# Values first, then queries and keys in rounds of seven block products woven into attention, in a one-core decoder layer

### What does this kernel compute?

```python
q = (x @ wq.T); k = (x @ wk.T); v = (x @ wv.T)         # x: (8, 256, 512), by heads of 128
s = einsum('bhgnd,bhmd->bhgnm', qg, k) / sqrt(128)     # mask: j <= i and i - j < 64
o = einsum('bhgnm,bhmd->bhgnd', softmax(s), v)
x = layernorm(x + o @ wo.T)                            # wo: (512, 4096)
Wg, Wu, Wd = (NF4_CODE[q] * absmax per block of 64)    # 1792 x 512, 1792 x 512, 512 x 1792
x = layernorm(x + (silu(x @ Wg.T) * (x @ Wu.T)) @ Wd.T)
```

### What was edited?

The values of all tokens are projected first, in 512-column matmuls with the tokens as the stationary factor, and stored in DRAM in split form. The queries and keys come from 40 rounds. A round treats a pair of 128-feature tiles for 1024 tokens as a 2x2 by 2x2 block product (blocks of 128 features x 256 inputs and 256 inputs x 512 tokens) with seven block products, each of them 2 x 3 matmuls of 512 columns; the sums of blocks are made ahead on GpSimd, for the tokens once (a second time for the second half of the tokens), for the weights per round. Products use two PSUM banks ("ababaab"); ACT copies bank a out three times a round, DVE adds or copies four results, and these are stored in DRAM (`qk_scr`), from which each attention step loads its five tiles. The first 32 products run before the attention steps; the rest are woven in, 4 or 5 to a step, in steps 0 to 56. A step is still one group and one sequence, but the order is by half of the sequences, then group, then sequence. The feed-forward weights now come in 84 chunks of 256 columns: 11 are expanded during the values, 5 during the first 32 products, and 68 in the feed-forward stage, three to a step. GpSimd now makes the low parts of queries, keys, `wo` and the hidden values.

```diff
-    def project(dst, unit, col, b, last_sem, by_halves=False):
-        for k in range(KT):
-            for n, (s, m) in enumerate(PASSES):
-                mm = nc.tensor.matmul(dst, w_parts[:, s, unit, k, col:col + P],
-                                      x_parts[:, m, k, bass.ds(b * N, N)], ...)
+    def values(j):
+        pe.wait_ge(xv_lo, j + 1)
+        for vh in range(2):
+            i = 2 * j + vh
+            if i >= 6:
+                pe.wait_ge(v_lo, i - 5)
+            for k in range(KT):
...
+                for n, (s, m) in enumerate(PASSES):
+                    mm = nc.tensor.matmul(bank[2 + i % 6], xv[:, j % 3, s, k, :], wv[:, vh, m, k, :], ...)
+    def product(p):
+        r, slot = divmod(p, SLOTS)                     # SLOTS = 7
+        pe.wait_ge(*wc_lo_counts(r, slot))
+        pe.wait_ge(xc_lo, 2 * SLOTS + (slot + 1 if r > SWITCH else 0))
+        if slot == 0 and r > 0:
+            pe.wait_ge(c21_done, r)
+        if slot == 1 and r > 0:
+            pe.wait_ge(c_added, 3 * r)
+        if slot in (2, 4, 5):
+            pe.wait_ge(s_copied, 3 * r + (2, 4, 5).index(slot) + 1)
+        if slot in (3, 6):
+            pe.wait_ge(c_added, 3 * r + (3, 6).index(slot) + 1)
+        to = W_BANK[BANK_OF[slot]]                     # "ababaab"
+        for k in range(2):
+            for n, (s, m) in enumerate(PASSES):
+                mm = nc.tensor.matmul(to, wc[:, slot, s, k, :], xc[:, slot, m, k, :],
+                                      start=(slot in (0, 1, 3) and k == 0 and n == 0), ...)
+        mm.then_inc(product_done, 1)
...
+    for j in range(TT):                                # TensorE, in order
+        values(j)
+    for p in range(AHEAD):                             # AHEAD = 32
+        product(p)
+    scores(0, 0)
+    for n in range(STEPS + 2):
+        if n < STEPS:
+            scores(n, 1)
+        placed(0)                                      # a product, where one is due
+        if 0 <= n - 2:
+            project_out(n - 2, 0)
+        placed(1)
+        if busy(n):
+            if 0 <= n - 2:
+                project_out(n - 2, 1)
+            if 0 <= n - 1:
+                context(n - 1)
+            placed(2)
+            scores(n + 1, 0)
+            placed(3)
+            turn_probs(n)
+            placed(4)
...
+    def after(p):                                      # ACT, after each product
+        r, slot = divmod(p, SLOTS)
+        act.wait_ge(product_done, p + 1)
+        if slot in (0, 2, 4):
+            keep(r, slot // 2)                         # copy(s_sb, bank a)
+        if r + 1 < R:
+            split_w(r + 1, slot)
+    def after(p):                                      # DVE, after each product
+        r, slot = divmod(p, SLOTS)
+        dve.wait_ge(product_done, p + 1)
+        if slot == 1:
+            combine(r, C11, 0, 1)                      # add(c_sb, bank b, s_sb)
+        if slot == 5:
+            combine(r, C22, 0, 3)
+            nc.vector.tensor_copy(c_sb[:, C21, :], W_BANK["a"]).then_inc(c21_done, 1)
+        if slot == 6:
+            combine(r, C12, 1, 2)
+        if r + 1 < R and slot in BY_DVE:
+            split_w(r + 1, slot)
...
+    for n in range(STEPS + 2):                         # ACT, in order
+        split_probs(n - 1); exps(n, 0); placed(0); exps(n, 1); placed(1)
+        split_context(n - 1, ...); placed(2); split_qk(n + 2); placed(3)
+        split_wo(...); placed(4)
...
+    for n in range(STEPS + 2):                         # DVE, in order
+        split_probs(n - 1); softmax_max(n, 1); invert_sum(n, 0); placed(0)
+        add_y(n - 2, 0); placed(1); invert_sum(n, 1); add_y(n - 2, 1)
+        split_context(n - 1, range(2)); placed(2); softmax_max(n + 1, 0); placed(3); placed(4)
...
+    EARLY = 16                                         # chunks before attention
+    PER_STEP = 3                                       # chunks in a feed-forward step
+    def ffn_chunks(s):
+        return range(min(CHUNKS, EARLY + PER_STEP * s), min(CHUNKS, EARLY + PER_STEP * (s + 1)))
```

More of the change, by code:

```diff
@@ new lines @@
+T, KT, TT = B * N, D // P, B * N // P
+QB, NB = 64, 4
+TILES = G * (HQ + 1)
+MG, GC = 7, 6 * 512
+CHUNKS = 84
+CW = MG * GC // CHUNKS
+TB = T // 512
+SCALE = float(P) ** -0.5
+WINDOW_START = (0, 0, QB, 2 * QB)
+SLOTS = 7
+BANK_OF = dict(zip(range(SLOTS), "ababaab"))
+C11, C22, C12, C21 = range(4)
+QUADS = ((0, 0), (1, 1), (0, 1), (1, 0))
+UNITS = []
+for a_ in range(0, G, 2):
+    UNITS += [(5 * a_ + 4, 5 * a_ + 9)] + [(5 * g_ + h_, 5 * g_ + h_ + 1) for g_ in (a_, a_ + 1) for h_ in (0, 2)]
+UPT = len(UNITS)
@@ new lines, with done_by, busy, rounds_of @@
+R = 2 * UPT
+SWITCH = UPT - 1
+PRODUCTS = SLOTS * R
+BPT = B // 2
+STEPS = G * B
+AHEAD = 32
+def done_by(n):
+    return min(PRODUCTS, AHEAD + (35 * (n + 1)) // 8)
+PLACES = range(5)
+PLACED = {}
+for n_ in range(STEPS):
+    todo_ = list(range(done_by(n_ - 1), done_by(n_)))
+    PLACED.update(zip([(n_, i_) for i_ in ((0, 2, 3, 4, 1)[:len(todo_)] if len(todo_) < 5 else PLACES)], todo_))
+def busy(n):
+    return (n, 0) in PLACED
+def rounds_of(gq):
+    return 5 * (gq // 2) + (3 if gq % 2 == 0 else 5)
@@ L98, in decoder_layer @@
[L98 to L107, removed]
@@ new lines, in decoder_layer, with turn_bank @@
+        pairs_ps = [ctx.enter_context(nc.psum_tensor(f"ps{n}", [P, 2, 512], F32)) for n in range(4)]
+        bank = [pairs_ps[n // 2][:, n % 2, :] for n in range(8)]
+        W_BANK = dict(a=bank[0], b=bank[1])
+        score = pairs_ps[1][:, :, :].rearrange("p b (j s m) -> p (b j) s m", j=2, s=2)
+        CTX, Y = bank[4:6], bank[6:8]
+        def turn_bank(n, bp):
+            return bank[4 + bp] if busy(n) else bank[bp]
+        X1_BANK = [bank[t % 4] for t in range(TT // 2)] + [bank[4 + t % 4] for t in range(TT // 2)]
@@ L245, in decoder_layer, with parked_count @@
+        def parked_count(parity, chunks):
+            return 16 * ((chunks + 1 - parity) // 2)
+        NORM_RANGES = ([(0, 8), (8, TT)] + [(4 * tb, 4 * tb + 4) for tb in range(TB - 1)]
+                       + [(TT - 4, TT - 2), (TT - 2, TT)])
+        FINAL = 2
         block = ctx.enter_context(nc.Block())
@@ L304, in _ @@
-            with sp.Fori((G - 1) * B, G * B - 2) as f:
-                chunk_traffic(f)
-            chunk_traffic(CHUNKS - 2, codes_left=False)
-            park(CHUNKS - 1)
-            for n, (lo_, hi_) in enumerate(NORM_RANGES[3:]):
+            load_w(0)
+            load_w(1)
+            for j in range(TT):
+                if j + 2 < TT:
+                    load_xr(j + 2)
+                if j > 0:
+                    store_v(2 * j - 1)
+                if j == 4:
+                    load_x(1)
+                if j == 7:
+                    load_x(2)
+                if j == 9:
+                    store_t(2)
+                if j == 10:
+                    load_x(3)
+                if j == 12:
+                    store_t(3)
+                if j == 13:
+                    for b in range(BPT):
+                        load_acc(0, b)
+                    sp.dma_start(ident[:, :], identity).then_inc(consts_loaded, 16)
+                    sp.dma_start(mask_sb[:, :, :], masks).then_inc(consts_loaded, 16)
+                store_v(2 * j)
+                if j in V_CHUNK:
+                    chunk(V_CHUNK[j], 0, EARLY)
@@ new lines, in _ @@
+            store_v(2 * TT - 1)
+            for p in range(AHEAD):
+                if p == 1:
+                    sp.wait_ge(v_done, 2 * TT)
+                    sp.wait_ge(wv_lo, 2 * KT)
+                    load_wo(0)
+                after(p)
+                if p in R_CHUNK:
+                    chunk(R_CHUNK[p], 0, EARLY)
+                if p == SLOTS * rounds_of(0):
+                    sp.wait_ge(xt_stored, 128)
+                    sp.wait_ge(xc_lo, 2 * SLOTS)
+                    load_qk(0)
+                    for n in range(3):
+                        sp.wait_ge(v_stored[n], 16 * len(range(n, 2 * TT, 3)))
+                    load_v(0)
+                if p == SLOTS * rounds_of(0) + 5:
+                    load_qk(1)
@@ new lines, in _ @@
+            park(EARLY - 1)
+            for n in range(STEPS):
+                if n + 2 < STEPS:
+                    load_qk(n + 2)
+                for place in PLACES:
+                    if place == 2 and n + 1 < STEPS:
+                        load_v(n + 1)
+                    if (n, place) in PLACED:
+                        after(PLACED[n, place])
+                gq, b = divmod(n, BPT)
+                if b == 2 and gq + 1 < 2 * G:
+                    load_wo(gq + 1)
+                last = n - (G - 1) * BPT - 3
+                if 0 <= last < BPT:
+                    store_acc(last)
+                if 1 <= last < BPT + 1:
+                    load_acc(1, last - 1)
+                if n == STEPS - 6:
+                    sp.wait_ge(product_done, PRODUCTS)
```

(276 more changed lines are left out.)

1309 lines of the change are left out of this document (660 added, 649 removed).

### What does the profiler show before the change?

One profiled execution on the slowest core, in us unless ns is written; L12 is line 12 of the kernel. 1 busy time (PEld: TensorE's weight loads), 2 busy tenths in 40 slices (PEclk: granted clock), 3 DMA queues, 4 the chain that ended last, 5 costly groups with the idle time before them and its releaser, 6 DMA issues.

```text
span 1698.1 us, 31382 instructions
## 1 busy us (share of the span) xinstructions
PE 1663.3 (98%) x10528; PEld 1508.3 (89%) x10528; DVE 1088.5 (64%) x2681; ACT 824.9 (49%) x2352; POOL 422.0 (25%) x352
## 2 busy tenths in 40 slices
PE   6999999999999999999999999999999999999997
PEld 5899999999999999999999999999888888888886
DVE  6777776777776777777777767877852323323246
ACT  4556556655655565566556556655621111111112
POOL 5322422332242234225222422522200000000002
PEclk8999999999999999999999999999999999999999
DMA  6411211121121112112211211111320110110102
GB/s 206 168 45 37 95 33 46 35 94 33 44 79 52 40 41 94 32 45 61 70 32 49 94 32 36 46 32 32 103 83 15 60 74 0 74 74 0 74 0 99
DMA packets 52280, 100.27 MB, mean 59 GB/s; under 512 B 5024, under 2 KB 42016, under 8 KB 49440
## 3 DMA queue, kind: packets, MB, share of 16 engines
q1 hardware_dynamic: 50352, 77.94, 14.1%
q10 hardware_dynamic: 1904, 22.02, 3.3%
HBM read 73.73 MB, written 26.21 MB: 59 GB/s over the span
## 4 chain that ended last, share of the span: by engine, by line
PE 92%; DVE 4%; issue 1%; ACT 1%; DMA 1%; POOL 0%; SPq 0%; DVEq 0%; ACTq 0%; POOLq 0%
PE proj L387 30%; PE ctx L467 20%; PE middle L504 9%; PE proj L504 9%; PE middle L456 5%; PE ctx L437 5%; PE ctx L524 4%; PE middle L524 4%; PE middle L416 3%; PE middle L458 2%; DVE pair_value L700 2%; PE proj L447 1%; DVE rounded L693 1%; ACT rounded L534 1%; ACT pair_value L616 0%
## 5 line engine op out<-in xcount | busy, mean ns | idle before, releaser
L387 PE MATMUL proj<-x_parts,rounded 128*128 (+1 forms) x4608 | 582.4, 285 | 7.5 <-DVE rounded L693 7.5
L387 PEld LDWEIGHTS proj<-x_parts,rounded 128*128 128x128 f32 x4608 | 568.0, 192 | 13.9 <-DVE x_parts L693 5.8
L467 PE MATMUL ctx<-rounded 128*128 128x512 f32 x1536 | 364.8, 393 | 1.5 <-DVE rounded L693 1.5
L467 PEld LDWEIGHTS ctx<-rounded 128*128 128x128 f32 x1536 | 283.5, 188 | 59.6 <-issue 1.8
L693 DVE TENSOR_TENSOR rounded<-proj,rounded 128x512 fp32r<-128x512 f32 (+2 forms) x256 | 150.5, 588 | 209.5 <-ACT rounded L534 209.2
L592 ACT ACTIVATE probs<-probs,neg_max 128x128 f32<-128x128 f32 x512 | 199.4, 391 | 158.9 <-DVE neg_max L779 158.9
L700 DVE COPY_PREDICATED pair_value<-code_bits,pair_value 128x1344 f32<-128x1344 uint8 (+2 forms) x192 | 223.2, 1163 | 0.1
L327 POOL TENSOR_TENSOR pair_value<-pair_value,absmax_sb 128x336 f32<-128x336 f32 x64 | 58.1, 908 | 604.7 <-DVE pair_value L700 604.7
L534 ACT ACTIVATE rounded<-proj 128x512 fp32r<-128x512 f32 (+2 forms) x256 | 131.3, 514 | 148.6 <-PE proj L387 147.7
L616 ACT ACTIVATE pair_value<-code_bits 128x336 f32<-128x336 uint8 x512 | 197.4, 468 | 10.1 <-DVE code_bits L710 7.7
L337 POOL TENSOR_TENSOR probs<-probs,row_inv 128x512 f32<-128x512 f32 x128 | 145.3, 1138 | 210.5 <-DVE row_inv L785 210.5
(11 more groups left out here) (69 smaller groups left out, 2062.8 us busy)
## 6 DMA issues: line engine op xcount, KB each, us to landing
ffn_parts<-pair_value SPq DMA_DIRECT2D x64, 336.0 KB, 3.0
rounded<-ffn_parts ACTq DMA_DIRECT2D x7, 3072.0 KB, 10.1
raw<-w_qkv SPq DMA_DIRECT2D x23, 512.0 KB, 5.1
code_sb<-codes SPq DMA_DIRECT2D x64, 168.0 KB, 2.2
absmax_sb<-absmax SPq DMA_DIRECT2D x128, 84.0 KB, 2.7
raw<-w_o SPq DMA_DIRECT2D x8, 1024.0 KB, 7.8
acc<-xT SPq DMA_DIRECT2D x7, 512.0 KB, 9.4
out<-acc SPq DMA_DIRECT2D x3, 1024.0 KB, 4.3
```

Source lines behind the costliest of these rows:

```text
L387: mm = nc.tensor.matmul(dst, w_parts[:, s, unit, k, col:col + P], x_parts[:, m, k, bass.ds(b * N, N)], start=(k == 0 and n == 0), stop=(k ...
L467: mm = nc.tensor.matmul(CTX[tt][:, 0:D], o_parts[:, s, h, tt * P:(tt + 1) * P], wo_parts[:, m, h, :], start=(h == 0 and n == 0), stop=(h = ...
```

### What were the times without the change?

| | |
|---|---|
| median of 3 runs | 1699.49 us |
| profiled execution, its own time | 1699.9 us |
| its span in the profile | 1698.1 us |
| granted TensorE clock, mean | 0.995 |
| TensorE busy | 1663.3 us (98%) |
| DVE / ACT / GpSimd busy | 1088.5 (64%) / 824.9 (49%) / 422.0 us (25%) |
| chain that ended last | PE 92%, DVE 4%, issue, ACT and DMA 1% each |
| DMA moved | 100.27 MB, mean 59 GB/s |

### What did the forecast say?

TensorE was taken to bound the kernel where the change acts: 1699.5 - 107 = 1592 us, plus 55 us of new waits (20 + 20 + 10 + 5) gave 1647, say 1645 us, range 1598 to 1692.

### What happened to the run time?

The edit cost 25.9% of the run time.

The changed kernel takes 2140.51 us (2137.7 to 2142.01, four runs) against 1699.63 us before: a ratio of 1.2588, 95% interval 1.2566 to 1.261. The profiled execution took 2139.16 us, its span is 2137.4 us. The forecast was 1645 us.

A forecast was written before the change was run, and what follows sets the result against it.

The forecast's parts named there:

- The products save 107 us of TensorE: TensorE path: 584 us removed, 89 us for values and 388 us for 280 products added; 107 us saved, giving 1592 us.
- Steps with products last about 15.7 us, new waits 10 us in all: Attention steps: DVE and ACT some 75% busy at about 15.7 us a step, so new waits add 10 us.
- The values' stage lasts 106 us by the transfers' bandwidth (+20): Values' stage: some 35 MB at about 330 GB/s lasts some 106 us rather than 89; ACT and DVE as full; about +20.
- The 32 products and the first step's wait (+20 over their 44): Ahead of attention: drains behind two banks have no other work to hide them, first step waits for queries; +20 us.
- The feed-forward stage: "it fits: +5": Feed-forward: 249 us DVE, 317 us ACT idle in 380; three chunks cost ACT 8.6 of 16.3 us a step; +5 us.
- The strongest way to slower: Attention: drains queue behind softmax on ACT and DVE; 2 us lost in each of 57 steps, about 1750 us; slower 0.10.

### Why was the prediction wrong?

The main cause: the expansion of the 4-bit weights was moved out of the attention steps, where a chunk had 18.75 us, into places where it has a third of a feed-forward step, 5.4 us, or the time of one tile of tokens in the values' stage. Its chunks hardly overlap there, because each waits for the transfer of the next chunk's codes, which is asked for only when the chunk before is finished. A round of 10.3 us, three to a step, makes a step 32 us where the matmuls need 16.3. With the expansion left out the changed kernel took 1686.0 instead of 2140.5 us; with the same work and only the codes asked for sooner (in the feed-forward stage into a second buffer) it took 1776.8 us, so 364 of those 455 us were the late request and the single buffer. One request moved ahead of two others in the feed-forward stage gave 258 us by itself. The other 91 us are half ahead of attention and half in the feed-forward stage. Of the latter 20 us are waits for the weights of a group; the rest was not taken apart.

Against its own sum of 1647 us the forecast missed 339 us in the feed-forward stage, some 100 us ahead of attention (300 us where its sum leaves 199) and some 50 us in the attention stage. Point by point:

- *The products save 107 us of TensorE.* The prices held: 1.38 us a product, 5.44 us an output projection. On the path little of it arrived. With the expansion left out, all that stands ahead of the feed-forward stage took 1210 us against 1225 us, and the kernel 1686.0 us, 13.7 us less than before.
- *Steps with products last about 15.7 us, new waits 10 us in all.* They last 16.1 us (917 us for the 57). The stage lasts 1020 us where the sum gave some 970: 64 x (18.75 - 9.13) = 616 us of old work, 344 us of products and the 10 us. 8.4 us of the rest is one wait (TensorE idle 1253.7 to 1262.1 us): loads of 5 MB for the feed-forward stage were asked for ahead of a step's queries and keys, ACT waited 12.3 us for these, and its other work stood behind. The remainder lies in the steps and in the drain of the pipeline at the stage's end; it was not split further.
- *The values' stage lasts 106 us by the transfers' bandwidth (+20).* The last value matmul begins at 167.5 us, with the expansion left out at 117.7 us. That is close to 106 us and a start, but by luck. With the expansion left out the DMA engines were busy only 72% of the first 112 us, and where they were full (1244 to 1258 us of the changed kernel) they carried 395 GB/s, not the estimated 330. What set the pace was again a circle: the tokens of the next tile are asked for behind a store of values, and their transfer made up 48% of the chain over the first 135 us. With the expansion in, the waits of the chunks stand in the same queue of SyncE and hold the loads of tokens too; this was not seen.
- *The 32 products and the first step's wait (+20 over their 44).* From the last values to the first scores 132 us passed, with the expansion left out 72 us. Of it 35.4 us went to one wait for SyncE: it was still in the waits of the last chunks of the values' stage and asked for the output weights at 196.8 us only, and ACT splits these ahead of the first drain.
- *The feed-forward stage: "it fits: +5".* **This is the step that failed**, by 339 us. It compared busy time with idle time: 249 us of DVE and 317 us of ACT were free in 380, and three chunks cost ACT 8.6 us of a 16.3 us step. As a bound for throughput that nearly holds: with the codes in time a step was 16.3 to 17.5 us, or 18.2 with the wait for the weights of a group. But the chunk is a circle through SyncE, a transfer, ACT, DVE, GpSimd and SyncE again, with one code buffer, and the time of the circle, not the busy time of its fullest engine, set the step: 1.8 us of issue, 2.9 us of transfer, 0.8 us for packing the codes on ACT and taking their bits on DVE, 2.5 us for the merges of the values on DVE, 2.2 us on GpSimd. The order of the requests could be read in the code of the change. The kernel before gave no warning: there the bits of the next chunk were taken behind the merges, the codes lay ready, and a step of 18.75 us had one chunk.
- *The strongest way to slower* looked for the loss in the drains of the products, 2 us a step. The steps with products lost less than 0.5 us each (16.1 us against some 15.65 of matmuls). The kernel became slower, but not in that way.

The granted clock of 0.80 in the feed-forward stage is a consequence. The chain of that stage holds no TensorE work from 1499 to 1570 us, and the clock was back at 0.94 to 0.96 once the codes came sooner. The Trainium skill says in "Perfetto Trace Analysis", section Roofline, that a kernel whose matmul and HBM utilization are both low is bound by latency, by stalls and dependencies. The trace of this stage fits that: the matmuls of a step need 16.3 of its 32.4 us, and the DMA engines are busy 21% of the stage, DVE 40%, ACT 33%. (TensorE's own busy share, 63%, holds the matmuls at the lower clock.)

### What carries over to other kernels?

Where work is moved to a place with less time per unit, count the time of its whole circle (request, transfer, each engine, the release of the buffer) beside the busy time of each engine: with one chunk in the circle at a time the circle is the price; with more in flight they share it, until the fullest engine sets the pace. A second buffer is not the whole of it: here the order of the requests gave 256 us of the stage (817 to 561), the second buffer with requests two chunks ahead another 41 (to 520). Look in the queue of the engine that issues the transfers for what a request stands behind; a load whose place is free is best asked for ahead of those that must wait. Moving one request gave 258 us here. Idle share of an engine is room only if its inputs can be there.

### What did the runs show of the hardware?

A run of 24 matmuls of 512 columns took 7.83 us after 12.4 us of idle TensorE, against 5.60 us where none preceded: 326 ns each for 233. The granted clock was 0.50 over the first 4 us of the run (1516 to 1520 us), the lower of the two levels, 1.2 GHz, and 1.00 from 1522 to 1524 us, the higher one, 2.4 GHz. The first ten matmuls took 4.60 us, 460 ns each. There it cost nothing, since TensorE was not on the chain.

GpSimd held DVE up where both worked on chunks. Timeline of the kernel with codes first for all chunks (GpSimd's two subtractions, then DVE's bits):

```profile
1502.88 2.71 POOL L1294 TENSOR_TENSOR hid<-hid_f,hid 128x512 fp32r<-128x512 f32 x2
...
1502.98 1.46 DVE L1059 TENSOR_TENSOR code_bits_late<-code_u_late,bit_of 128x256 int32<-128x256 int32 x1 [2.39 <-ACT code_u_late L758]
```

The bits take 0.42 us where GpSimd rests and 1.46 us here. The Trainium skill, "SBUF — State Buffer", section "Summary: rules for kernel authors", says that of a DVE operation with two SBUF inputs and a GpSimd operation that reads SBUF the later one is blocked until the first is done. The trace agrees nearly: half of 2.71 us puts the end of the first subtraction at 1504.2 us, 0.42 us more would be 1504.6, and the bits end at 1504.44. Such waits count once the chunks overlap. With the codes asked for early the 204 merges took 236 us of DVE, against 171 us in the changed kernel.
